# A graph network's edge GRU: part of its target rows gathered raw in the batch norm, the rest in slots by a fixed plan

## The chip, the cores and the metric

The program runs on one core of one Trainium2 chip. The metric is the time of one execution in microseconds of the device. The core's engines work side by side: TensorE (PE in the rows, its weight loads PEld), VectorE (DVE), ScalarE (ACT), GpSimd (POOL) and SyncE (SP, which only issues transfers). They meet at semaphores. GpSimd issues the indirect DMAs, which fetch or store rows by a list of row numbers.

## The reference, cut to what matters

Four graph layers are applied one after another to a table x of 100000 nodes x 128 floats, over the same 25000 edges (src, dst), sorted by dst. Each reads h = relu(layernorm(x)) and adds its result to x. The second layer ends in a batch norm over all nodes, and the third is a GRU whose input is the sum of messages that arrive at a node:

```
x = x + batch_norm(g)            # g: the second layer's sum, 100000 x 128; x after it is "x2"
h = relu(layernorm(x))
msg = h[src] @ W_msg.T + b_msg + embed[type]
messages = segment_sum(msg, dst)
x = x + gru_cell(messages, h)    # r, z, n gates; messages are zero where no edge arrives
h = relu(layernorm(x)) ...       # fourth layer
```

The batch norm is (g - mu) / sqrt(var + eps) * gamma + beta, with mu and var over the nodes; the kernel brings it to x2 = x1 + A * g + B, with A and B a row of 128 each that every node shares.

## The kernel before, in words

The edges are 200 tiles of 125 rows, worked on in 50 groups of four tiles (`TILE` = 4, `EP` = 125, so a group has 500 edges and an indirect DMA carries one tile's rows). Nodes are worked on in 196 groups of 512 rows. Each stage is a `Block`: every engine has its own program, written as a body per group with a software pipeline (`has(i - 3)` is the part that works on group i - 3), and all engines meet at a barrier at the end of a stage. `sweep` (L43) writes the first and last groups out and puts the middle into a loop of `unroll` groups; `every` (L1239) writes out all of them. `f.after(sem, g)` waits until the step of group g that raises `sem` is done, and `f.landed` until a DMA is.

The stages around the change, in order:

- **Batch norm** (L2414): SyncE streams the g half of each node row (512 of 1024 bytes of the table `XG`, which holds x1 and g side by side) through eight buffers, TensorE turns it, VectorE takes statistics. At the end A and B are made (L2485). GpSimd has no program there.
- **Dense GRU** (L2747): all nodes are treated as if no message arrived; it makes x2 and h of every node, stores them side by side in the table `X2H` (1 KB a row), and stores the GRU's output to `out`.
- **Messages** (L2494): GpSimd gathers h of the sources, four indirect DMAs a group (L2511); TensorE turns them and multiplies, ScalarE copies out of PSUM and stores, VectorE only makes one-hot rows of the edge types (L2534). Behind its last group GpSimd gathers x2 and h of the first two target groups (L2515).
- **Shared segments** (L2590, `share_segments`): sums of segments that cross a tile's border; GpSimd gathers two more target groups meanwhile.
- **Edge GRU** (L2593): the GRU again, for the nodes where edges arrive. TensorE turns h of the targets (L2720), adds the messages up with a selector (`add_up`), makes the gates (L2729 to L2732) and turns the new state back (L2738); VectorE makes the differences d, q and hnew (L2657 to L2667) and, five steps after the transposes, writes `out` = state + x2 (L2652, semaphore `fin`). It writes into one of four buffers, and so waits until the scatter of four groups earlier has landed. GpSimd scatters the rows to their nodes in `out` (L2640, helper L1261), and SyncE stores them for the next stage.
- **Leaving** (L2944): the fourth layer.

Target rows are held by `RowsAhead` (L1223): 16 slots, group g in slot g % 16. In the edge GRU (L2633) GpSimd first gathers groups 4 to 15, and then for each group waits for `fin`, gathers the group 16 later into the slot that came free, and scatters. Its whole program is one queue in this order.

Of the kernel before, what the change touches and what calls it, by code (L numbers as in the profile page):

```python
# [30 lines left out]
D = 128  # L31
# [2379 lines left out]
                sums[4](pe)  # L2411

def batch_norm(nc, m, a):  # L2414

    N = m.N
    n = -(-N // ROWS)
    with Phase(m, "BN") as P:
        g, st = P.slots("g", [128, TILE, D], count=8), P.sb("stats", [128, n * 6])  # L2420
        mv, c = P.sb("mv", [128, 2]), P.sb("c", [128, 8])
        s_in, s_T, s_s, s_v, s_a, s_r = P.sems("g_in", 8), P.sem("turned"), P.sem("stats"), P.sem("chain"), P.sem("sqrt"), P.sem("rows")
        rest = N - (n - 1) * ROWS

        def rows_of(i):
            count = rest if isinstance(i, int) and i == n - 1 else ROWS
            return m.XG[bass.ds(i * ROWS, count), D:2 * D].rearrange("(p j) f -> p j f", j=TILE), count // TILE

        with nc.Block() as block:
            @block.sync  # L2430
            def _(sp):
                def body(i, u, has):
                    f = Flow(sp, has)
                    f.after(s_T, i - 8)
                    rows, q = rows_of(i)
                    sp.dma_start(g[u][0:q], rows).then_inc(s_in[u], 16)

                sweep(sp, 0, n, n - 1, body, unroll=8, back=8, ahead=0, special=1)

            @block.tensor  # L2440
            def _(pe):
                def body(i, u, has):
                    f = Flow(pe, has)
                    f.landed(s_in, i, u)
                    f.after(s_s, i - 4)
                    q = rows_of(i)[1]
                    for j in range(TILE):
                        last = nc.tensor.transpose(m.bank[u % 4][:, j * q:(j + 1) * q], g[u][0:q, j, :], m.ident[0:q, 0:q])
                    last.then_inc(s_T, 1)

                sweep(pe, 0, n, n - 1, body, unroll=8, back=4, ahead=0, special=1)

                pe.wait_ge(s_v, 8)
                for k in range(2):
                    last = nc.tensor.matmul(m.bank[4][:, k * D:(k + 1) * D], c[:, 3 + k:4 + k].to_broadcast([128, 128]), m.ident[:],
                                            start=True, stop=True)
                last.then_inc(s_r, 1)

            @block.vector
            def _(dve):  # L2460
                def body(i, u, has):
                    f = Flow(dve, has)
# [24 lines left out]

            @block.scalar
            def _(act):
                act.wait_ge(s_v, 1)  # L2490
                nc.scalar.activation(c[:, 0:1], mv[:, 1:2], ACT.Sqrt, bias=m.col["eps"]).then_inc(s_a, 1)

def messages(nc, m, a, targets):  # L2494

    n = m.T // TILE
    with Phase(m, "G4") as P:
# [3 lines left out]
        hT, trow, one = P.slots("hT", [128, EG]), P.slots("types", [3 * TYPES, EG]), P.slots("onehot", [3 * TYPES, EG], BF16)  # L2501
        s_i, s_T, s_hT, s_m, s_one, s_v, s_hl = (P.sem(k) for k in ("idx", "T", "hT", "m", "onehot", "v", "firstlast"))
        s_g, s_ty, s_vo = (P.sems(k) for k in ("got", "types", "v_out"))
        P.s_pad = P.sem("pads")

        with nc.Block() as block:
            @block.gpsimd
            def _(pool):
                def body(i, u, f):
                    f.after(s_T, i - 4)  # L2510
                    gather(pool, f, rows_of_src, i, u, m.X2H.rearrange("n (k f) -> (n k) f", k=2), h_whole, s_g)  # L2511

                pool.wait_ge(s_i, 1)
                every(pool, n, body)
                targets.fetch(pool, 2)  # L2515

            @block.sync
            def _(sp):
# [9 lines left out]
            @block.vector  # L2528
            def _(dve):
                def body(i, u, has):  # L2530
                    f = Flow(dve, has)
                    f.landed(s_ty, i, u)
                    f.after(s_m, i - 4)
                    nc.vector.tensor_scalar(one[u][:], trow[u][:], m.type_id[:], None, ALU.is_equal).then_inc(s_one, 1)  # L2534

                clear_pads(nc, P, dve)
                sweep(dve, 0, n, n - 1, body, back=4, ahead=0, special=0)

            @block.scalar
            def _(act):  # L2540
# [17 lines left out]

                nc.scalar.activation(rows_of_src[:], m.i_src[:], ACT.Copy, scale=2.0, bias=1.0).then_inc(s_i, 1)
                pads_clear(P, act)  # L2560
                sweep(act, 0, n, n + 2, body, back=6, ahead=0, special=0)

            @block.tensor
            def _(pe):
# [22 lines left out]
                        first_last_sums(nc, m, V[v], i - 2).then_inc(s_hl, 1)  # L2587

                sweep(pe, 0, n, n + 1, body, back=4, ahead=0, special=0)
    share_segments(nc, m, "G4_shared", gpsimd=lambda pool: targets.fetch(pool, 2))  # L2590

def gru(nc, m, a, targets):  # L2593
# [2 lines left out]
    np_, W, span = EP, EG, EP  # L2596
    n = m.T // TILE
    with Phase(m, "B5") as P:
        x = [t[0:np_] for t in targets.whole]
        out_whole = P.slots("out", [128, TILE, D])  # L2600
        out = [o[0:np_] for o in out_whole]
        P.padded += [t[96:128] for t in out_whole]
# [12 lines left out]
        with nc.Block() as block:  # L2615
            @block.sync
            def _(sp):
# [6 lines left out]
                        f.after(s["fin"], i - 5)  # L2624
                        sp.dma_start(edge_rows(m.XD, i - 5), out_whole[v][:]).then_inc(s_o[v], 16)

                sweep(sp, -4, n, n + 4, body, unroll=16, back=5, ahead=4, special=0)
                finish(sp, s_o, n)

            @block.gpsimd  # L2630
            def _(pool):
                f = Flow(pool, lambda g: 0 <= g < n)
                for i in range(-10, n + 6):  # L2633
                    if f.has(i + 10) and i + 10 >= targets.fetched:
                        w = (i + 10) % 16
                        f.after(s["fin"], i - 6)
                        gather(pool, f, m.i_dst, i + 10, w, m.X2H, targets.whole, targets.landed)
                    if f.has(i - 6):
                        f.after(s["fin"], i - 6)
                        scatter(pool, f, m.i_dstf, i - 6, (i - 6) % 4, m.out, out_whole, s_sc)  # L2640
                finish(pool, s_sc, n, 64)

            @block.vector
            def _(dve):
                def body(i, u, has):
                    f = Flow(dve, has)
                    if has(i - 5):
# [1 line left out]
                        f.after(s["back"], i - 5)  # L2649
                        f.landed(s_o, i - 9, v)  # L2650
                        f.landed(s_sc, i - 9, v, 64)
                        nc.vector.tensor_tensor(out[v][:], bB[0:np_, :].rearrange("p (c f) -> p c f", c=TILE), x[(u - 5) % 16][:, :, 0:D], ALU.add)\  # L2652
                          .then_inc(s["fin"], 1)
                    if has(i - 3):
                        v = (u - 3) % 4
# [20 lines left out]
                        nc.vector.tensor_tensor(hnm[v % 2][:], rn[v % 2][:], bI[:, 0:W], ALU.add).then_inc(s["rn"], 1)  # L2676

                clear_pads(nc, P, dve)
                sweep(dve, -2, n, n + 4, body, unroll=16, back=9, ahead=2, special=0)

            @block.scalar
            def _(act):
# [23 lines left out]
                        f.after(s["q"], i - 5)  # L2706
                        nc.scalar.activation(z[v][:], bZ[:, 0:W], ACT.Sigmoid, bias=m.col["b_z"]).then_inc(s["z"], 1)

                sweep(act, 0, n, n + 4, body, unroll=16, back=9, ahead=0, special=0)

            @block.tensor
            def _(pe):
                def body(i, u, has):
                    f = Flow(pe, has)
                    if has(i):
                        w = u % 16
                        f.landed(targets.landed, i, w, 64)
                        f.after(s["hT"], i - 1)
                        for c in range(TILE):
                            last = nc.tensor.transpose(bT[:, c * span:(c + 1) * span], x[w][:, c, D:2 * D], m.ident[0:span, 0:span])  # L2720
                        last.then_inc(s["T"], 1)
                    if has(i - 1):
                        v = (u - 1) % 4
# [20 lines left out]
                sweep(pe, -1, n, n + 3, body, unroll=16, back=5, ahead=1, special=0)  # L2744

def gru_dense(nc, m, a):  # L2747
# [321 lines left out]
def network(nc, m, a):  # L3069

    with ExitStack() as ctx:
# [23 lines left out]
        third_layer(nc, m, a)  # L3095
        incoming(nc, m, a)
        self_and_incoming(nc, m, a)
        batch_norm(nc, m, a)
        gru_dense(nc, m, a)
        targets = RowsAhead(nc, m, "x2_and_h_of_targets", m.i_dst, m.X2H, 2 * D, 16)  # L3100
        messages(nc, m, a, targets)
        gru(nc, m, a, targets)
        targets.stack.close()
# [20 lines left out]
```

## Time and profile before

| what | us |
|---|---|
| median of 3 runs (lowest, highest) | 5491.69 (5487.5, 5491.9) |
| the profiled execution | 5490.66 |
| its span, first to last instruction | 5488.8 |
| batch norm, load stream to last statistics | 3141 to 3323 |
| dense GRU | 3336 to 4258 |
| messages | 4260 to 4531 |
| shared segments | 4531 to 4545 |
| edge GRU | 4545 to 5066 |
| leaving | 5066 to 5488 |

Times in the stages are microseconds from the span's start. Over the whole span TensorE is busy 80%, VectorE 66%, ScalarE 51% and GpSimd 65%, but these shares are averages over stages with different limits, so each stage is read by itself. In rows of groups the first number behind the bar is the busy time in us, the second the mean duration of one instruction in ns, and behind the next bar stands the idle time just before these instructions, with what ended it; "issue" there is time in which the engine waited for nothing that the profile shows.

### The profile page before, as it was taken

To read this page: it belongs to the slowest core of one execution; us is meant where nothing else is said; L and a number is where in the kernel's file an instruction comes from. 1 tells how busy PE (TensorE), PEld (TensorE's weight loads), DVE (VectorE), ACT (ScalarE), POOL (GpSimd) and SP (SyncE) were. 2 spreads that over 40 slices of the span, in tenths; PEclk is the share of its full clock that TensorE was granted. 3 is DMA by queue.
4 is the path that set the end of the run, shared out by engine and by line. 5 is a ranking of instruction groups with operands and counts; after the bars stand their busy time and mean duration, and the time that the engine had idled before them with its cause. 6 is when DMAs were issued, how large, how long until landed. Compare 5 with 4: busy or idle time off the path is not lost. (4 is left out here: it accounts for less than half of the span.)

```text
span 5488.8 us, 104268 instructions
## 1 busy us (share of the span) xinstructions
PE 4389.7 (80%) x24851; PEld 3275.7 (60%) x24851; DVE 3642.1 (66%) x13945; ACT 2802.7 (51%) x6163; POOL 3558.3 (65%) x3627
## 2 busy tenths in 40 slices
PE   6989887879899986347676478999999897775875
PEld 4657655548776875346555345666666794433874
DVE  7979876768667877443487378999999104444652
ACT  4668765768636855332111005888888223222431
POOL 5767575767406601757678605888887777776787
PEclk8999999999999998559999799999999558998987
DMA  6456586878698878546777598998997335443664
GB/s 211 160 164 206 191 245 207 278 234 291 238 317 269 288 267 272 153 152 229 235 165 146 80 290 248 286 285 281 285 285 254 106 115 167 140 142 106 143 115 63
DMA packets 713033, 1140.16 MB, mean 208 GB/s; under 512 B 103188, under 2 KB 373891, under 8 KB 712514
## 3 DMA queue, kind: packets, MB, share of 16 engines
q1 hardware_dynamic: 539086, 903.30, 50.8%
q0 software_dynamic: 134400, 161.92, 14.6%
q10 hardware_dynamic: 39348, 72.75, 3.6%
q8 instruction: 69, 1.13, 0.1%
q14 instruction: 130, 1.06, 0.1%
HBM read 626.38 MB, written 532.96 MB: 211 GB/s over the span
## 5 line engine op out<-in xcount | busy, mean ns | idle before, releaser
L1254 POOL DMA_INDIRECT G_V<-layer_rows,i_tb x400 | 377.9, 945 | 377.8 <-POOLq L284 227.1
L1278 PE MATMUL bank<-first_last_indicators,G_V 125*128 (+1 forms) x1600 | 273.3, 293 | 180.1 <-DVE G_V L2026 180.1
L2806 POOL TENSOR_TENSOR P_gA<-P_x,bn_scale 128x512 f32<-128x512 f32 x196 | 250.1, 1276 | 229.5 <-DMA P_x<-node_table 202.8
L2199 POOL DMA_INDIRECT out<-O_out,i_srcf x200 | 319.7, 1599 | 106.5 <-issue 52.1
L1278 PEld LDWEIGHTS bank<-first_last_indicators,G_V 125*128 125x128 f32 x1600 | 277.5, 261 | 184.3 <-issue 129.5
L1254 POOL DMA_INDIRECT G_x<-node_table,i_src x200 | 191.5, 957 | 299.2 <-POOLq L284 238.6
L2199 POOL DMA_INDIRECT node_table<-H_out,H_rows_of_src x200 | 322.1, 1610 | 96.4 <-issue 56.0
L2887 ACT ACTIVATE P_xh<-P_xh,P_nb,P_rs 128x128 f32<-128x128 f32 x784 | 320.3, 479 | 0.0
L1731 PE MATMUL bank<-B_S,B_V 127*128 127x125 f32 x2000 | 275.9, 282 | 43.8 <-DVE B_S L1707 32.6
L2812 POOL TENSOR_TENSOR P_d<-P_hT,P_n 128x512 f32<-128x512 f32 x196 | 249.1, 1271 | 58.3 <-ACT P_n L2882 54.4
L1731 PEld LDWEIGHTS bank<-B_S,B_V 127*128 127x128 f32 x2000 | 251.7, 197 | 54.5 <-issue 44.5
L3054 PE MATMUL bank<-O_L,O_eq 125*125 125x128 f32 x1592 | 219.3, 305 | 76.8 <-ACT O_out L3017 71.5
L1707 DVE TENSOR_SCALAR B_S<-bank,dst_keys,inverse_degree_dst 127x125 f32<-127x125 f32 x800 | 269.6, 400 | 9.3 <-PE bank L1696 4.3
L3054 PEld LDWEIGHTS bank<-O_L,O_eq 125*125 125x125 f32 x1592 | 211.6, 217 | 83.2 <-ACT O_out L3017 47.7
L1261 POOL DMA_INDIRECT node_table<-B_xg,i_dstf x200 | 194.9, 975 | 95.4 <-issue 55.4
L1254 POOL DMA_INDIRECT x_of_sources<-x,i_src x200 | 189.5, 948 | 101.8 <-ACT A_h_src L1378 52.0
L1254 POOL DMA_INDIRECT x_and_h_of_targets<-x_and_h,i_dst x200 | 206.0, 1030 | 74.1 <-issue 60.3
L1254 POOL DMA_INDIRECT x_of_targets<-x,i_dst x200 | 188.7, 943 | 100.9 <-issue 60.0
L2937 PEld LDWEIGHTS bank<-P_x,ident 128*128 128x128 f32 x1568 | 209.4, 194 | 68.6 <-issue 63.3
L1146 POOL DMA_INDIRECT positions_of_targets<-es_posf,es_i_position x200 | 199.7, 999 | 75.8 <-issue 57.3
L1261 POOL DMA_INDIRECT out<-B_out,i_dstf x200 | 201.6, 1008 | 60.9 <-issue 60.6
L1254 POOL DMA_INDIRECT lookup_row<-degree_and_position,es_i_row x200 | 189.7, 949 | 78.4 <-issue 60.3
(480 smaller groups left out, 13975.6 us busy)
## 6 DMA issues: line engine op xcount, KB each, us to landing
P_x<-node_table SPq DMA_DIRECT2D x196, 512.0 KB
x_and_h<-P_xh SPq DMA_DIRECT2D x195, 512.0 KB
B_V<-values SPq DMA_DIRECT2D x250, 256.0 KB, 3.0
BN_g<-node_table SPq DMA_DIRECT2D x195, 256.0 KB
out<-P_out SPq DMA_DIRECT2D x195, 256.0 KB
node_table<-G_xg SPq DMA_DIRECT2D x95, 512.0 KB
values<-G_V SPq DMA_DIRECT2D x150, 256.0 KB
node_table<-lookup_xg SPq DMA_DIRECT2D x52, 512.0 KB
```

Source lines behind the costliest of these rows:

```text
L1146: pool.indirect_dma_start(out=PLACES, out_offset=index_of(i_position, i, c), in_=posf[:, i * TILE + c:i * TILE + c + 1], in_offset=None, b ...
L1254: pool.indirect_dma_start(out=rows[u][:, c, :], out_offset=None, in_=table, in_offset=index_of(index, i, c)).then_inc(landed[u], 16)
L1261: pool.indirect_dma_start(out=table, out_offset=index_of(index, i, c), in_=rows[u][:, c, :], in_offset=None, bounds_check=table.shape[0] - ...
L1278: last = nc.tensor.matmul(m.bank[7][:, bass.ds((i * TILE + c) * 2, 2)], V[0:EP, c, :], m.ind[0:EP, bass.ds(i * TILE + c, 1), :].rearrange( ...
L1707: last = nc.vector.tensor_scalar(S[u][:, cs], bank[0:EP + 2, cs], m.kext[0:EP + 2, t], m.inv_d[0:EP + 2, t], ALU.is_equal, ALU.mult)
L1731: last = nc.tensor.matmul(bank[:, cs], V[u][0:EP + 2, c, :], S[u][:, cs], start=True, stop=True)
L2199: pool.indirect_dma_start(out=table, out_offset=index_of(index, i, c), in_=out[u][:, c, :], in_offset=None, bounds_check=table.shape[0] - ...
L2806: nc.gpsimd.tensor_tensor(t[v % 2][:], x[v][:, :, D:2 * D], m.Arow[:].unsqueeze(1).to_broadcast([128, TILE, D]), ALU.mult)\
L2812: nc.gpsimd.tensor_tensor(dT[v % 2][:], hT[v][:], nT[v][:], ALU.subtract).then_inc(s["d"], 1)
L2887: last = nc.scalar.activation(h[(u - 3) % 8][:, j, :], x2[(u - 3) % 8][:, j, :], ACT.Relu, scale=rs[v][:, j:j + 1], bias=nb[v][:, j:j + 1])
L2937: last = nc.tensor.matmul(bX[:, c * D:(c + 1) * D], m.ident[:], x[v][:, c, 0:D], start=False, stop=True, skip_group_check=True)
L3054: last = nc.tensor.matmul(to, same, rows, start=(k == 0), stop=(k == len(own) - 1))
```

## The change

`RowsAhead` with its 16 slots is no longer used for x2 and h of the targets; `TargetSlots` takes its place, with 16 kept slots and 4 free ones. In the batch norm GpSimd gathers the raw rows (x1 and g, from `XG`) of the target groups 0, 3, 6, ... 45 into the kept slots, 64 indirect DMAs (`fetch_raw`). In the messages `TargetRows` makes x2 and h of these rows in place: every third step VectorE multiplies by A, adds B, adds both, and takes the layer norm's statistics; ScalarE takes the root and writes h with four ReLUs. The other 34 groups are still gathered from `X2H`: four of them (1, 2, 4, 5) in the messages and the shared segments as before, and 30 in the edge GRU, where a plan made when the program is written says for every step j which group is gathered after `fin` of j into the next slot that came free, at most eight groups ahead. Step 0 gathers group 7, step 1 group 8, step 2 group 10, and so on; of three steps two gather, until step 41. GpSimd's scatter of group j follows the gather of step j. In the edge GRU the programs of VectorE and TensorE are now written out for all groups, as are those of VectorE and ScalarE in the messages, and the loops of SyncE and ScalarE in the edge GRU have 4 groups where they had 16.

```diff
 def batch_norm(nc, m, a, targets):
...
+            @block.gpsimd
+            def _(pool):
+                targets.fetch_raw(pool)
...
+class TargetSlots:
+    KEPT, EVERY, FREE, LEAD = 16, 3, 4, 8
+
+    def __init__(self, nc, m):
+        n = m.T // TILE
+        self.nc, self.m, self.stack = nc, m, ExitStack()
+        self.kept = [self.tile(f"kept{k}") for k in range(self.KEPT)]
+        self.landed = m.sems("x2_and_h_landed", self.KEPT + self.FREE)
+        self.slot, self.use = {}, {}
+        uses, free = [0] * (self.KEPT + self.FREE), list(range(self.KEPT, self.KEPT + self.FREE))
+        for k in range(self.KEPT):
+            self.take(k * self.EVERY, k, uses)
+        self.gathered = [g for g in range(n) if g not in self.slot]
+        self.behind = {j: [] for j in range(-1, n)}
+        ahead = list(self.gathered)
+        for j in range(-1, n):
+            if j >= 0:
+                free.append(self.slot[j])
+            while ahead and free and (ahead[0] <= j + self.LEAD or j < 0):
+                g = ahead.pop(0)
+                self.take(g, free.pop(0), uses)
+                self.behind[j].append(g)
...
+    def gather(self, pool, g, table, whole):
+        for c in range(TILE):
+            pool.indirect_dma_start(out=whole[self.slot[g]][:, c, :], out_offset=None, in_=table, in_offset=index_of(self.m.i_dst, g, c))\
+                .then_inc(self.landed[self.slot[g]], 16)
+
+    def fetch_raw(self, pool):
+        for k in range(self.KEPT):
+            self.gather(pool, k * self.EVERY, self.m.XG, self.kept)
+
+    def fetch(self, pool, first, end):
+        for g in self.behind[-1][first:end]:
+            self.gather(pool, g, self.m.X2H, self.whole)
+
+    def wait(self, eng, g):
+        eng.wait_ge(self.landed[self.slot[g]], 64 * self.use[g])
...
+class TargetRows:
...
+    def values(self, dve, k):
+        if self.has(k):
+            nc, m, f = self.nc, self.m, Flow(dve, self.has)
+            x, g = self.rows(k)
+            self.targets.wait(dve, k * self.targets.EVERY)
+            nc.vector.tensor_tensor(self.t[k % 2][:], g, m.Arow[0:EP, :].unsqueeze(1).to_broadcast([EP, TILE, D]), ALU.mult).then_inc(self.s_t, 1)
+            nc.vector.tensor_tensor(x, x, m.Brow[0:EP, :].unsqueeze(1).to_broadcast([EP, TILE, D]), ALU.add).then_inc(self.s_b, 1)
+            f.after(self.s_t, k)
+            f.after(self.s_b, k)
+            nc.vector.tensor_tensor(x, x, self.t[k % 2][:], ALU.add).then_inc(self.s_x2, 1)
+            f.after(self.s_x2, k)
+            self.ln.stats(dve, f, k, k % 4, [x[:, c, :] for c in range(TILE)])
...
+    def roots(self, act, k):
+        if self.has(k):
+            self.ln.root(Flow(act, self.has), k, k % 4)
+
+    def scales(self, dve, k):
+        if self.has(k):
+            self.ln.finish(Flow(dve, self.has), k, k % 4)
+
+    def hidden(self, act, k):
...
+            f.after(self.ln.s_nb, k)
+            self.ln.relu(h, [x[:, c, :] for c in range(TILE)], k % 4).then_inc(self.s_h, 1)
...
 messages: gpsimd
-                targets.fetch(pool, 2)
+                targets.fetch(pool, 0, 2)
 messages: vector
-                sweep(dve, 0, n, n - 1, body, back=4, ahead=0, special=0)
+                for i in range(n):
+                    body(i, i % 4, lambda g: 0 <= g < n)
+                    if i % 3 == 0:
+                        rows.values(dve, i // 3)
+                    if i % 3 == 2:
+                        rows.scales(dve, i // 3)
 messages: scalar
-                sweep(act, 0, n, n + 2, body, back=6, ahead=0, special=0)
+                for i in range(n + 3):
+                    body(i, i % 4, lambda g: 0 <= g < n)
+                    if i % 3 == 1:
+                        rows.roots(act, i // 3)
+                    if i % 3 == 0:
+                        rows.hidden(act, i // 3 - 1)
...
 gru: gpsimd
-                for i in range(-10, n + 6):
-                    if f.has(i + 10) and i + 10 >= targets.fetched:
-                        w = (i + 10) % 16
-                        f.after(s["fin"], i - 6)
-                        gather(pool, f, m.i_dst, i + 10, w, m.X2H, targets.whole, targets.landed)
-                    if f.has(i - 6):
-                        f.after(s["fin"], i - 6)
-                        scatter(pool, f, m.i_dstf, i - 6, (i - 6) % 4, m.out, out_whole, s_sc)
+                for i in range(n):
+                    f.after(s["fin"], i)
+                    for g in targets.behind[i]:
+                        targets.gather(pool, g, m.X2H, targets.whole)
+                    scatter(pool, f, m.i_dstf, i, i % 4, m.out, out_whole, s_sc)
 gru: vector
-                sweep(dve, -2, n, n + 4, body, unroll=16, back=9, ahead=2, special=0)
+                for i in range(-2, n + 5):
+                    body(i, i % 4, lambda g: 0 <= g < n)
 gru: tensor
-                        w = u % 16
-                        f.landed(targets.landed, i, w, 64)
+                        targets.wait(pe, i)
 network
-        batch_norm(nc, m, a)
+        targets = TargetSlots(nc, m)
+        batch_norm(nc, m, a, targets)
         gru_dense(nc, m, a)
-        targets = RowsAhead(nc, m, "x2_and_h_of_targets", m.i_dst, m.X2H, 2 * D, 16)
+        targets.open_free()
         messages(nc, m, a, targets)
```

## Rows read from the trace of the kernel before

**Rows 1.** Windows: stretch, its us, busy us of each engine (instructions), clock, DMA share, GB/s.
```profile
3141.00:3323.00 182.00, 129.66 (x784) 83.96 (x784) 136.36 (x196) 0.00 (x0) 0.00 (x0) 0.97 1.12 282
4260.00:4531.00 271.00, 253.02 (x1200) 230.77 (x1200) 26.85 (x54) 59.57 (x101) 198.18 (x208) 0.50 0.38 111
4545.00:5066.00 521.00, 384.30 (x1400) 213.85 (x1400) 235.44 (x504) 155.33 (x250) 392.53 (x384) 0.91 0.45 142
4548.00:4561.00 13.00, 8.71 (x28) 6.57 (x29) 3.52 (x16) 2.35 (x4) 9.65 (x12) 0.50 0.95 300
```

**Rows 2.** Waits, GRU, 4612 to 4968: total us, times, longest.
```profile
DVE B_out L2652 <- DMA out<-B_out,i_dstf: 193.6, 33, 6.4
```

**Rows 3.** Groups of GpSimd and VectorE, GRU, 4612 to 4968.
```profile
L1254 POOL DMA_INDIRECT x_and_h_of_targets<-x_and_h,i_dst x133 | 141.4, 1063 | 40.5 <-issue 40.5
L1261 POOL DMA_INDIRECT out<-B_out,i_dstf x135 | 134.7, 998 | 41.1 <-issue 41.1
L2657 DVE TENSOR_TENSOR B_d<-B_hT,B_n 128x500 f32<-128x500 f32 x33 | 22.1, 670 | 0.0
```

**Rows 4.** Timeline of the GRU: start us, us, engine, line, operation, idle before.
```profile
4545.97 0.94 POOL L1254 DMA_INDIRECT x_and_h_of_targets<-x_and_h,i_dst  x1 [3.80 <-POOLq L284]
...
4587.46 0.69 DVE L2652 TENSOR_TENSOR B_out<-bank,x_and_h_of_targets 125x512 f32<-125x512 f32 x1
4594.53 0.68 DVE L2652 TENSOR_TENSOR B_out<-bank,x_and_h_of_targets 125x512 f32<-125x512 f32 x1
...
4612.41 1.02 POOL L1261 DMA_INDIRECT out<-B_out,i_dstf  x1 [0.30 <-issue]
...
5054.18 0.98 POOL L1261 DMA_INDIRECT out<-B_out,i_dstf  x1 [0.30 <-issue]
```

**Rows 5.** Groups of the messages, 4300 to 4500.
```profile
L1254 POOL DMA_INDIRECT G_h<-x_and_h,G_rows_of_src x159 | 151.5, 953 | 48.5 <-issue 48.5
...
L2553 ACT ACTIVATE G_V<-bank 125x512 f32<-125x512 f32 x40 | 23.9, 597 | 83.4 <-PE bank L2582 83.4
...
L2534 DVE TENSOR_SCALAR G_onehot<-G_types,type_id 27x500 bf16<-27x500 f32 x40 | 20.3, 507 | 181.6 <-PE bank L2582 181.6
```

**Rows 6.** Timeline of the messages' end.
```profile
4511.55 0.94 POOL L1254 DMA_INDIRECT G_h<-x_and_h,G_rows_of_src  x1 [0.30 <-issue]
...
4515.05 1.07 PE L2571 MATMUL bank<-ident,G_h 125*128 125x125 f32 x4
```

**Rows 7.** DMA view, 4260 to 4548: queue, packets, MB, share; issues, us to landing.
```profile
q0 software_dynamic: 7168, 15.22, 20.8%
...
G_h<-x_and_h,G_rows_of_src POOLq DMA_INDIRECT x200, 2.6
```

**Rows 8.** Waits of the batch norm, 3150 to 3310.
```profile
PE bank L2448 <- DMA BN_g<-node_table: 44.0, 172, 1.5
```

**Rows 9.** DMA view of the batch norm, 3141 to 3323: rate in 40 slices, queue.
```profile
GB/s 139 279 291 292 280 284 293 290 290 289 291 291 290 290 290 290 291 290 290 290 290 290 290 291 290 290 290 290 290 290 290 290 290 290 290 290 290 290 290 117
...
q1 hardware_dynamic: 103130, 51.21, 111.9%
```

**Rows 10.** Groups of GpSimd, end of the GRU, 4973 to 5056.
```profile
L1261 POOL DMA_INDIRECT out<-B_out,i_dstf x62 | 64.0, 1031 | 18.9 <-issue 18.6 <-DMA out<-B_out,i_dstf 0.3
```

**Rows 11.** Timeline of ScalarE, start of the last stage.
```profile
5070.57 1.28 ACT L1362 ACT_TABLE_LOAD   x1 [37.48 <-DVE O_ln_mv L1356]
5071.86 0.30 ACT L1362 ACTIVATE O_ln_sd<-O_ln_mv,bias_columns 125x4 f32<-125x4 f32 x1
...
5074.01 1.63 ACT L1378 ACTIVATE O_h<-O_x,O_ln_nb,O_ln_rs 125x128 f32<-125x128 f32 x4
```

**Rows 12.** DMA view of the GRU, 4548 to 5066.
```profile
q0 software_dynamic: 15232, 34.50, 22.5%
```

**Rows 13.** DMA view of a layer stage, 1500 to 1650.
```profile
DMA packets 25910, 46.65 MB, mean 311 GB/s; under 512 B 2883, under 2 KB 14409, under 8 KB 25907
```

**Rows 14.** Groups of VectorE, last stage, 5066 to 5480.
```profile
L1352 DVE BATCH_NORM_STATS2 O_ln_st<-O_x 125x6 f32<-125x128 f32 x200 | 43.3, 279 | 0.5 <-DMA O_x<-x_of_dst 0.5
```

**Rows 15.** Timeline of GpSimd in a step of the GRU.
```profile
4653.23 1.33 POOL L1254 DMA_INDIRECT x_and_h_of_targets<-x_and_h,i_dst  x1 [0.30 <-issue]
...
4663.90 1.34 POOL L1254 DMA_INDIRECT x_and_h_of_targets<-x_and_h,i_dst  x1 [0.30 <-issue]
```

More of the change, by code:

```diff
@@ L2411, in _, with batch_norm @@
                 sums[4](pe)
-def batch_norm(nc, m, a):
+def batch_norm(nc, m, a, targets):
     N = m.N
@@ L2491, in _, with take, tile, open_free @@
                 nc.scalar.activation(c[:, 0:1], mv[:, 1:2], ACT.Sqrt, bias=m.col["eps"]).then_inc(s_a, 1)
+class TargetSlots:
[19 more added lines that the diff above has]
+                self.behind[j].append(g)
+    def take(self, g, slot, uses):
+        uses[slot] += 1
+        self.slot[g], self.use[g] = slot, uses[slot]
+    def tile(self, name):
+        return self.stack.enter_context(self.nc.sbuf_tensor("x2_and_h_" + name, [128, TILE, 2 * D], F32))
+    def open_free(self):
+        self.whole = self.kept + [self.tile(f"free{k}") for k in range(self.FREE)]
+    def gather(self, pool, g, table, whole):
[10 more added lines that the diff above has]
+        eng.wait_ge(self.landed[self.slot[g]], 64 * self.use[g])
+    def rows(self, g):
+        return self.whole[self.slot[g]][0:EP]
@@ new lines, with __init__, has, rows @@
+class TargetRows:
+    def __init__(self, nc, m, P, targets):
+        self.nc, self.m, self.targets = nc, m, targets
+        self.ln = Norm(nc, m, P, TILE, name="x2")
+        self.t = P.slots("gA", [EP, TILE, D], count=2)
+        self.s_t, self.s_b, self.s_x2, self.s_h = (P.sem(k) for k in ("gA", "x1_shifted", "x2", "h_of_targets"))
+    def has(self, k):
+        return 0 <= k < self.targets.KEPT
+    def rows(self, k):
+        whole = self.targets.kept[k]
+        return whole[0:EP, :, 0:D], whole[0:EP, :, D:2 * D]
+    def values(self, dve, k):
[17 more added lines that the diff above has]
+    def hidden(self, act, k):
+        if self.has(k):
+            f = Flow(act, self.has)
+            x, h = self.rows(k)
+            f.after(self.ln.s_nb, k)
+            self.ln.relu(h, [x[:, c, :] for c in range(TILE)], k % 4).then_inc(self.s_h, 1)
@@ L2503, in messages @@
         s_g, s_ty, s_vo = (P.sems(k) for k in ("got", "types", "v_out"))
+        rows = TargetRows(nc, m, P, targets)
         P.s_pad = P.sem("pads")
@@ L2589, in _ @@
                 sweep(pe, 0, n, n + 1, body, back=4, ahead=0, special=0)
-    share_segments(nc, m, "G4_shared", gpsimd=lambda pool: targets.fetch(pool, 2))
+    share_segments(nc, m, "G4_shared", gpsimd=lambda pool: targets.fetch(pool, 2, 4))
 def gru(nc, m, a, targets):
@@ L2598, in gru @@
     with Phase(m, "B5") as P:
-        x = [t[0:np_] for t in targets.whole]
         out_whole = P.slots("out", [128, TILE, D])
@@ L2625, in body @@
                         sp.dma_start(edge_rows(m.XD, i - 5), out_whole[v][:]).then_inc(s_o[v], 16)
-                sweep(sp, -4, n, n + 4, body, unroll=16, back=5, ahead=4, special=0)
+                sweep(sp, -4, n, n + 4, body, back=5, ahead=4, special=0)
                 finish(sp, s_o, n)
@@ L2651, in body @@
                         f.landed(s_sc, i - 9, v, 64)
-                        nc.vector.tensor_tensor(out[v][:], bB[0:np_, :].rearrange("p (c f) -> p c f", c=TILE), x[(u - 5) % 16][:, :, 0:D], ALU.add)\
+                        nc.vector.tensor_tensor(out[v][:], bB[0:np_, :].rearrange("p (c f) -> p c f", c=TILE), targets.rows(i - 5)[:, :, 0:D], ALU.add)\
                           .then_inc(s["fin"], 1)
@@ L2707, in body @@
                         nc.scalar.activation(z[v][:], bZ[:, 0:W], ACT.Sigmoid, bias=m.col["b_z"]).then_inc(s["z"], 1)
-                sweep(act, 0, n, n + 4, body, unroll=16, back=9, ahead=0, special=0)
+                sweep(act, 0, n, n + 4, body, back=9, ahead=0, special=0)
             @block.tensor
@@ L2715, in body @@
                     if has(i):
-                        w = u % 16
-                        f.landed(targets.landed, i, w, 64)
+                        targets.wait(pe, i)
                         f.after(s["hT"], i - 1)
                         for c in range(TILE):
-                            last = nc.tensor.transpose(bT[:, c * span:(c + 1) * span], x[w][:, c, D:2 * D], m.ident[0:span, 0:span])
+                            last = nc.tensor.transpose(bT[:, c * span:(c + 1) * span], targets.rows(i)[:, c, D:2 * D], m.ident[0:span, 0:span])
                         last.then_inc(s["T"], 1)
@@ L2742, in body @@
                         add_up(nc, m, f, i + 1, (u + 1) % 4, V, S, bA[(u + 1) % 2], s_V, s_sel, s_agg)
-                sweep(pe, -1, n, n + 3, body, unroll=16, back=5, ahead=1, special=0)
+                for i in range(-1, n + 4):
+                    body(i, i % 4, lambda g: 0 <= g < n)
 def gru_dense(nc, m, a):
```

## The prediction

> **What bounds the kernel now.** These three are what the diff touches.
>
> In the GRU the waits then name the limit: VectorE's write of `out` sits idle 193.6 us in 33 steps until a scatter of four groups earlier has landed [rows 2]. The scatters come from GpSimd's queue, which never waits: only the issue gap of 0.305 us (40.5 us over 133) stands between its DMAs [rows 3]. Four gathers and four scatters make a step, 4 x (1.063 + 0.305) + 4 x (0.998 + 0.305) = 10.7 us; before the scatters pile up, `out` was written 7.06 us apart [rows 4]. So the GRU is bound by its count of indirect DMAs, and the pace of the arithmetic, 7.06 us, comes next.
>
> In the messages two limits nearly coincide. GpSimd needs 4 x (0.953 + 0.305) = 5.03 us a group [rows 5], and TensorE ends with it: the last transposes start at 4515.05, just when the last gather, issued from 4511.55 [rows 6] and 0.94 + 2.6 us later landed [rows 7], is there. Whatever lengthens GpSimd's gathers there lengthens the stage. In the batch norm TensorE waits for loads 172 times [rows 8], and the load stream stands at 290 GB/s from end to end [rows 9].
>
> **GRU: gathers removed.** Of the 46 groups gathered in this stage 30 remain: sixteen come from the kept slots, and four still come early. But the order changes too. Before, twelve groups are gathered from 4545.97 while the pipeline fills, and the first scatter follows at 4612.41 [rows 4]; now nothing is gathered until `fin` of group 0, written at 4587.46 + 0.69, and GpSimd idles the first 42 us. From 4588.2 it has 30 steps with gather and scatter at 10.7 and 20 with a scatter alone. The latter cost 4 x (1.031 + 0.305) = 5.34 us, from the tail where only scatters run [rows 10]. Sum 321 + 107 = 428 us, so the last scatter ends at 5016.2, where it now ends at 5054.18 + 0.98 = 5055.2 [rows 4]: -39 us. The 11 us from there to the next stage stay.
>
> Does GpSimd starve? Group j+8 is gathered after `fin` of j, and its own `fin` is needed eight steps later, 8 x 428 / 50 = 68 us. The path is 5.4 us of issuing, 2.6 us of landing, and five steps of 7.06 or 35 us from transposes to `fin`: 43 us. So VectorE may pause, GpSimd does not. Its steps go 10.7, 10.7, 5.3, a mean of 8.9, above 7.06: the bound stays. If VectorE stretched no DMA (0.94 and 0.98 us each) a full step would be 10.1, a scatter step 5.1, and the gain 60; for waits that fall badly I allow a gain of only 33.
>
> Two small things at the head: the first sigmoid now finds the square root's table in place and needs a load, 1.28 us where the trace shows one [rows 11], so up to 1.3 late; the DMA engines, 0.95 busy there [rows 1], lose twelve groups of gathers, perhaps 3 us gained. I take 0 for both together, with -3 and +1.3 as ends. The loops written out on VectorE and TensorE, and the shorter loops elsewhere, I cost at nothing: VectorE has 193.6 us of waiting over it [rows 2]. Without that cover the trace has no row for it; an instruction stream that came late would show as idle time on TensorE, and would count only beyond 8.9 - 7.06 us a step.
>
> **Batch norm: gathers added.** 64 indirect DMAs take GpSimd 64 x 1.26 = 81 us of a stage of 182 in which it has nothing else, so their issue is hidden; it would show only if it more than doubled. Their bytes are not hidden: 64 x 128 rows x 1 KB = 8.39 MB into engines already full. By the stream's own pace that is 8.39 / 290 = 28.9 us. By packet time: in the GRU the queue of gathers and scatters spends 22.5% of 518 us on 34.5 MB, 3.38 us a MB [rows 12], so 28.3 us; in the messages 20.8% of 288 us on 15.22 MB [rows 7], 33 us. But the batch norm's packet time, 111.9% of 182 us [rows 9], is 1.12 times its wall time, which turns 28.3 into 25. Below, nothing: a layer stage carries 311 GB/s in the mean [rows 13], the stage would need 290 + 46 in that room, and if it had it the gathers would be free. I take 25 (0 to 33), near the GRU's row, which has the same 1 KB rows. The dense GRU between uses none of this.
>
> **Messages: x2 and h added.** Per kept group VectorE gets three tensor-tensors of 125x512 (0.67 us each [rows 3]), four statistics (0.9 us in all [rows 14]) and four aggregates and two small products, some 0.7 us more by my estimate: 3.6 us, sixteen times 58 us. ScalarE gets a root and four ReLUs, 0.30 + 1.63 us [rows 11], together 31 us. VectorE waits 181.6 of 200 us, and ScalarE some 2 us in each step before its copy of the values [rows 5] and about as much before its copy of the transposes. So both are hidden, with the next copy in ScalarE's queue behind them and TensorE waiting for that only 4 us later; uncovered, ScalarE's part would be the 31 us.
>
> Not hidden is what VectorE does to GpSimd. In the GRU a gather takes 1.063 us against 0.953 in the messages, a scatter 0.998 against an undisturbed 0.98 [rows 3 to 5]: 0.50 us a step, in which VectorE runs three tensor-tensors with both inputs in SBUF (d, q, hnew, 2.0 us). A kept group brings three alike, so 16 x 0.50 = 8 us, with no slack at the end of the stage. Bounds: 0, and 16 x 2.0 = 32 if each holds GpSimd throughout.
>
> The Trainium skill ("SBUF — State Buffer", Who interferes with whom) says that a VectorE instruction with two SBUF inputs and a GpSimd instruction that reads SBUF keep each other out for the whole instruction. The trace agrees only in part: 0.50 of 2.0 us was lost. By the page alone the sum would end above the time before, as in B.
>
> **Sum.** -39 + 25 + 8 = -6 us. The profiled execution took 5490.66 us (span 5488.8 and 1.9 around it), 1.0 below the median of 5491.69; so 5484.7 by its own account, some 5485 as a median.
>
> **The rivals.** A: the batch norm hides the gathers. For it: GpSimd idle, and 311 GB/s elsewhere; against it: 290 flat, and a DMA share above one. -39 + 8 = -31, 5460. The Trainium skill ("DMA: Bandwidth & Descriptors", Where 436 GB/s comes from) puts a core's HBM limit at some 358 GB/s. By that, 290 would leave room and A would hold; the flat row speaks against it.
>
> B, the other side: the tensor-tensors hold GpSimd for their whole length. Sixteen times 2.0 us in the messages is +32, and -39 + 25 + 32 = +18, 5509. It decides from a stretch of 25 us there, 1.6 a kept group, since that makes the sum +11. For it: single gathers of 1.34 us in the GRU [rows 15]; against it: the mean loss is a quarter of that. The page on SBUF named above describes this mechanism.
>
> C: the change doesn't do what it says. Gathers with a lead of eight groups come late, the loop through `fin` sets the GRU's period, and half the gain is lost: -20 + 25 + 8 = +13, 5504. Against it: 43 us of path for 68.
>
> **How the numbers follow.** A measurement of this kernel tells about 0.2%, 11 us, from no change. Forecast 70%, its own range 5473 to 5497: below -11 us 0.24, within 0.43, above 0.03. A 17%, all faster. B 8% and C 5%, all slower. Faster 0.24 + 0.17 = 0.41, same 0.43, slower 0.03 + 0.08 + 0.05 = 0.16. The range reaches from A to C, 5461 to 5505, with about 0.2 outside.
>
> **What would show it.** Batch norm: the stage 25 us longer, at 290 GB/s or a little more; at 182 us A holds. Messages: some 279 us, gathers of 1.0 us in the mean; 300 us means B. GRU: first scatter at the first `fin`, VectorE's wait for scatters still the longest, the last scatter 428 us after the first; GpSimd waiting for `fin` in mid-stage means C. I am wrong altogether if the gathers hold back the batch norm's own end, or if the written-out loops slow an engine.

## The result and the profile after

The changed kernel takes 5476.28 us in the median of 8 runs (5469.21 to 5488.18), the kernel before 5493.23 in 8 runs beside them. The ratio is 0.9973, 95% interval 0.9964 to 0.9982: about 15 us faster, where I forecast 5485 and 6 us. The profiled executions differ by the same amount, with spans of 5488.8 and 5474.1 us. Cut at the first load or gather of a stage, or at the first clearing of its buffers, they give:

| stretch | before, us | after, us | forecast | measured |
|---|---|---|---|---|
| up to the first load of g | 3141.6 | 3139.2 | 0 | -2.4 |
| batch norm | 190.8 | 215.2 | +25 | +24.4 |
| dense GRU | 928.9 | 928.7 | 0 | -0.2 |
| messages and shared segments | 284.3 | 292.8 | +8 | +8.5 |
| edge GRU | 521.1 | 476.2 | -39 | -44.9 |
| leaving | 422.2 | 421.9 | 0 | -0.3 |

The windows of after answer to [rows 1]: stretch, its us, busy us of PE, PEld, DVE, ACT, POOL (instructions), clock, DMA share, GB/s.

```profile
3139.00:3344.00 205.00, 153.58 (x780) 98.89 (x780) 135.59 (x194) 0.00 (x0) 60.79 (x64) 0.80 1.11 291
4282.50:4561.00 278.50, 255.75 (x1200) 232.30 (x1200) 80.45 (x262) 88.39 (x182) 206.70 (x208) 0.50 0.36 108
4575.50:5051.50 476.00, 372.93 (x1400) 215.21 (x1400) 235.87 (x504) 155.42 (x251) 328.44 (x320) 0.91 0.44 137
```

GpSimd has 60.79 us of work in the batch norm, where it had none, and 64 us less in the GRU. In the messages VectorE went from 26.85 to 80.45 us, which costs no time by itself; GpSimd went from 198.18 to 206.70 with the same 208 instructions, and that stretches the stage.

The DMA view of the batch norm (3139 to 3354) answers to [rows 9]: the rate in 40 slices, then queue, packets, MB, share of 16 engines.

```profile
GB/s 159 309 311 310 307 310 307 306 309 305 310 305 311 305 308 303 287 292 288 287 289 287 290 291 290 290 290 290 290 290 290 290 291 290 290 290 290 237 0 0
...
q1 hardware_dynamic: 103130, 51.21, 92.7%
q0 software_dynamic: 3072, 8.39, 13.3%
```

The rate is 307 while the gathers run and falls back to the old 290 when they end, in the 17th slice: the added bytes share full DMA engines with the stream, with a small bonus.

GpSimd's and VectorE's timeline in the GRU answers to [rows 4].

```profile
4613.82 0.69 DVE L2776 TENSOR_TENSOR B_out<-bank,x_and_h_kept 125x512 f32<-125x512 f32 x1
```
```profile
4614.77 1.14 POOL L2539 DMA_INDIRECT x_and_h_kept<-x_and_h,i_dst  x1 [42.05 <-DVE B_out L2776]
...
4620.09 1.02 POOL L1261 DMA_INDIRECT out<-B_out,i_dstf  x1 [0.31 <-issue]
...
5039.48 0.98 POOL L1261 DMA_INDIRECT out<-B_out,i_dstf  x1 [0.30 <-issue]
```

GpSimd waits 42.05 us for the first `fin`, and from there its chain runs 425.7 us to the end of the last scatter, 5040.46. I had said 428. The waits of the stage (4575 to 5060: total us, times, longest) answer to [rows 2], and here the picture is another than the one I expected:

```profile
DVE B_rn L2797 <- PE bank L2856: 198.2, 50, 10.0
...
PEld bank L2844 <- DMA x_and_h_kept<-x_and_h,i_dst: 41.0, 14, 5.5
PE bank L2844 <- DMA x_and_h_kept<-x_and_h,i_dst: 38.4, 14, 5.4
...
DVE B_out L2776 <- DMA out<-B_out,i_dstf: 2.9, 1, 2.9
```

VectorE's wait for scatters, 193.6 us before, is one wait of 2.9. In its place TensorE waits for gathered rows (L2844), and VectorE for TensorE. GpSimd's queue (4575 to 5052) is without a gap all the same: behind the 42.1 us of the head nearly all its idle time is issue, as in [rows 3].

```profile
L1261 POOL DMA_INDIRECT out<-B_out,i_dstf x200 | 208.9, 1044 | 61.0 <-issue 60.1 <-DMA out<-B_out,i_dstf 0.6 <-DVE B_out L2776 0.3
L2539 POOL DMA_INDIRECT x_and_h_kept<-x_and_h,i_dst x72 | 71.4, 991 | 63.7 <-DVE B_out L2776 42.1 <-issue 21.6
L2539 POOL DMA_INDIRECT x_and_h_free<-x_and_h,i_dst x48 | 48.2, 1004 | 14.6 <-issue 14.6
```

### The profile page after: what moved, and what is told of

Its sections match the earlier page's. It is cut to its first block and busy times, and to the rows that moved or that the text cites. A ratio compares the mean times of both kernels' runs of the same rounds, so it can differ in the third digit from the quotient of the medians.

```text
span 5474.1 us, 104438 instructions
## 1 busy us (share of the span) xinstructions
PE 4412.0 (81%) x24851; PEld 3300.3 (60%) x24851; DVE 3695.7 (68%) x14153; ACT 2834.6 (52%) x6245; POOL 3567.8 (65%) x3627
## 5 line engine op out<-in xcount | busy, mean ns | idle before, releaser
L1731 PE MATMUL bank<-B_S,B_V 127*128 127x125 f32 x2000 | 279.3, 284 | 42.1 <-DVE B_S L1707 32.2
L1254 POOL DMA_INDIRECT G_h<-x_and_h,G_rows_of_src x200 | 199.1, 996 | 67.7 <-issue 60.7
```

Of the source, the lines that this page charges most:

```text
L1254: pool.indirect_dma_start(out=rows[u][:, c, :], out_offset=None, in_=table, in_offset=index_of(index, i, c)).then_inc(landed[u], 16)
L1731: last = nc.tensor.matmul(bank[:, cs], V[u][0:EP + 2, c, :], S[u][:, cs], start=True, stop=True)
```

## Experiments

My theory was the prediction's: bytes in full DMA engines in the batch norm, VectorE's tensor-tensors in the messages, GpSimd's count of indirect DMAs in the GRU. After the result one rival was added: that rows which come late to TensorE now set the GRU's length. Stage lengths in us, cut as above, one profiled execution each; the time is that execution's, or a median where five or six were timed:

| run | batch norm | messages | GRU | time |
|---|---|---|---|---|
| changed kernel | 215.2 | 292.8 | 476.2 | 5476.3 (8) |
| 1 half rows | 205.5 | 290.6 | 475.0 | 5464.1 |
| 2 no products | 215.6 | 284.0 | 473.0 | 5465.4 |
| 3 no hidden | 215.7 | 292.6 | 472.1 | 5475.5 |
| 4 eight free slots | 215.1 | 292.1 | 461.9 | 5463.0 (5) |
| 5 twelve kept, twelve free | 209.6 | 292.2 | 460.6 | 5463.4 (5) |
| 6 rows in PSUM | 215.4 | 284.5 | 474.9 | 5471.9 |
| 7 two half rows | 220.4 | 291.0 | 474.1 | 5484.2 |
| 8 lead of five | 215.5 | 296.1 | 694.1 | 5703.2 |
| 9 runs 5 and 6 together | 209.3 | 284.6 | 458.6 | 5450.4 (6) |
| 10 lead of thirteen | 215.7 | 294.0 | 478.0 | 5486.5 |
| 11 two buffers | 215.5 | 292.3 | 474.0 | 5477.6 |

A stage that a run leaves alone shows the noise: the GRU 472 to 476, the messages 290.6 to 296.1. The code ahead of the batch norm, which no run touches, ended anywhere from 3139 to 3157 us, so stages are compared and not single times.

**Batch norm: runs 1 and 7.**

```diff
+        halves = self.m.XG.rearrange("n (k f) -> (n k) f", k=2)
-            self.gather(pool, k * self.EVERY, self.m.XG, self.kept)
+            for c in range(TILE):
+                pool.indirect_dma_start(out=self.kept[k][:, c, 0:D], out_offset=None, in_=halves, ...)   # run 7: once for each half
```

> The batch norm gathers 512 bytes of each of the 64 x 128 rows instead of 1 KB (x1's half alone; VectorE's first product then reads that half in place of g, so x2 and h are wrong values, and all other work is as in the changed kernel). Theory, the bytes weigh because the DMA engines are full: half of the 24.5 us goes, so the stage from the first load of g to the first load of the dense GRU takes some 203 us (it was 190.7 before and 215.2 after the change). Rival, each row or each indirect DMA has its price whatever its size, or GpSimd's issue counts: the stage stays at 213 to 216 us.

> Each kept row comes in two gathers of 512 bytes in place of one of 1 KB (both from the table's halves by the same index, so the values are wrong): the bytes are as in the changed kernel, the gathers are 128 in place of 64. Bytes alone: the batch norm stays at 215 us. Split as the run with 512 bytes of each row suggests (9.7 of 24.5 us came back with half the bytes, so 19.4 by the bytes and 5.1 by 64 gathers): 220. A price per row or per gather alone: 235 or more. GpSimd's issue, 128 x 1.26 = 161 us, is hidden in all of them.

Half the bytes in the same 64 gathers cost 14.7 us in place of 24.4; the same bytes in 128 gathers of half rows 29.6. (Half of the cost, as I expected of run 1, would be 12.2.) So neither the gather nor the row is the price by itself, and the bytes are most of it. The DMA view of run 1's batch norm says how:

```profile
GB/s 135 300 292 291 291 291 290 289 291 290 290 292 289 289 292 290 289 291 290 290 290 290 290 290 290 290 290 290 290 290 290 291 290 290 290 290 291 171 0 0
...
q0 software_dynamic: 2048, 4.20, 7.2%
```

With rows of 512 bytes the rate stays at 290, and 4.20 MB / 290 is 14.5 us (run 7: 8.40 / 290 = 29.0). Only rows of 1 KB lift it to 307. The three times also fit the split expected of run 7, some 19.4 us by the bytes and 5 for each 64 gathers; a price per row and one per gather can't be told apart by them. Twelve kept groups (runs 5 and 9) cost 18.5 to 18.8 us, three quarters of 24.4.

One more rival stands in the rows. TensorE's granted clock in the batch norm fell from 0.97 to 0.80, and it fell while the gathers run. The first 84 us before and the first 86 after:

```profile
3141.00:3225.00 84.00, 58.87 (x349) 38.47 (x349) 60.15 (x87) 0.00 (x0) 0.00 (x0) 0.94 1.10 281
3139.00:3225.00 86.00, 67.53 (x252) 43.62 (x252) 43.33 (x62) 0.00 (x0) 60.79 (x64) 0.53 1.08 299
```

From 3150 to 3225 SyncE's loads waited for TensorE once, for 0.8 us, and TensorE itself waited for loads 45 times; the DMA engines moved more in a second than before, not less; and run 7, with a clock of 0.80 in its first 54 us and 0.98 in the next 100, is the longer one. No run held the clock alone.

**Messages: runs 2, 3 and 6.** Run 2 takes out the three tensor-tensors, run 3 ScalarE's part, run 6 moves one input of each tensor-tensor to PSUM:

```diff
+        self.t = [b[0:EP, :].rearrange("p (c f) -> p c f", c=TILE) for b in m.bank[5:7]]
+        self.A, self.B = (m.bank[4][0:EP, k * D:(k + 1) * D].unsqueeze(1).to_broadcast([EP, TILE, D]) for k in range(2))
...
+            nc.vector.tensor_tensor(self.t[k % 2], g, self.A, ALU.mult).then_inc(self.s_t, 1)
+            nc.vector.tensor_tensor(x, x, self.B, ALU.add).then_inc(self.s_b, 1)
+            nc.vector.tensor_tensor(x, x, self.t[k % 2], ALU.add).then_inc(self.s_x2, 1)
```

> The three tensor-tensors that VectorE runs for each kept group in the messages are left out (x2 of the kept groups stays the raw x1; statistics, root, ReLUs and the loops as written out stay). Theory, they stretch GpSimd's gathers: messages and shared segments go from 292.9 us back to 284 to 286, and the mean gather of h from 0.99 to 0.95 us. Rival, ScalarE's added work or the written-out loops make the 8.6 us: the stages stay at 291 to 294 us, and the gathers at 0.99.

> The root and the four ReLUs of ScalarE and the two small products behind the root on VectorE are left out for the kept groups (their h stays the raw g); the three tensor-tensors and the statistics stay. Theory, ScalarE's part is hidden: messages and shared segments stay at 290 to 294 us. Rival, ScalarE's 31 us (the next copy waits behind them) make the 8.6 us: 284 to 286 us.

> The rows A and B and the product A * g of the kept groups stand in PSUM in place of SBUF in the messages, so that each of the three tensor-tensors reads one input from SBUF and one from PSUM; same work, same instructions. Theory, GpSimd's gathers are stretched by VectorE instructions with both inputs in SBUF: messages and shared segments 284 to 286 us, the mean gather of h 0.95 us, execution some 5468. Rival, any VectorE instruction of that length stretches them, or their writes do: 291 to 294 us and 0.99.

Without the tensor-tensors the stage is back at 284.0 (284.3 before the change); without ScalarE's part it stays at 292.6. Run 6 does all the work and still takes 284.5. GpSimd's gathers of h in the changed kernel, in run 2 and in run 6 (busy us, mean ns of one):

```profile
L1254 POOL DMA_INDIRECT G_h<-x_and_h,G_rows_of_src x200 | 199.1, 996 | 67.7 <-issue 60.7 <-ACT G_rows_of_src L2682 7.0
```
```profile
L1254 POOL DMA_INDIRECT G_h<-x_and_h,G_rows_of_src x200 | 190.6, 953 | 67.7 <-issue 60.7 <-ACT G_rows_of_src L2676 7.0
```
```profile
L1254 POOL DMA_INDIRECT G_h<-x_and_h,G_rows_of_src x200 | 190.9, 954 | 67.7 <-issue 60.6 <-ACT G_rows_of_src L2690 7.0
```

And the first of the three tensor-tensors, in the changed kernel and in run 6:

```profile
L2584 DVE TENSOR_TENSOR G_gA<-x_and_h_kept,bn_scale 125x512 f32<-125x512 f32 x16 | 10.7, 672 | 0.0
```
```profile
L2591 DVE TENSOR_TENSOR bank<-x_and_h_kept,bank 125x512 f32<-125x512 f32 x16 | 10.8, 676 | 0.0
```

It takes as long in either form; only the place of its operands differs, and GpSimd's 8.2 us come and go with it. (The first of the three then also writes to PSUM; the other two still write to SBUF.)

How the 8.5 us come about can be read gather by gather. In the changed kernel 16 of the 200 gathers, one for each kept group, take 1.22 to 2.36 us, and each of them ends 0.02 to 0.03 us behind the third tensor-tensor. The 172 that no tensor-tensor overlaps take 0.95 in the mean, and so do the 12 that were 0.37 us or more under way when one began. One of the 16 and the gather behind it (timeline of the changed kernel):

```profile
4310.55 2.36 POOL L1254 DMA_INDIRECT G_h<-x_and_h,G_rows_of_src  x1 [0.30 <-issue]
...
4310.81 0.67 DVE L2584 TENSOR_TENSOR G_gA<-x_and_h_kept,bn_scale 125x512 f32<-125x512 f32 x1
...
4311.41 0.67 DVE L2585 TENSOR_TENSOR x_and_h_kept<-x_and_h_kept,bn_shift 125x512 f32<-125x512 f32 x1
...
4312.18 0.69 DVE L2588 TENSOR_TENSOR x_and_h_kept<-x_and_h_kept,G_gA 125x512 f32<-125x512 f32 x1
...
4313.21 0.94 POOL L1254 DMA_INDIRECT G_h<-x_and_h,G_rows_of_src  x1 [0.30 <-issue]
```

So GpSimd isn't slowed a little by each tensor-tensor: one gather is held until the three are through, and the loss, 0.27 to 1.41 us a kept group, depends on where they meet it. The noise of the stage goes with it: 290.6 us where the mean gather took 985 ns (run 1), 296.1 where it took 1012 (run 8).

**GRU: runs 4, 5 and 11.** More free slots let GpSimd gather in the 42 us at the head. `KEPT, EVERY, FREE, LEAD` become 16, 3, 8, 13 in run 4 and 12, 4, 12, 16 in run 5, and

```diff
+        nT = P.slots("n", [128, W], count=2) * 2     # S and agg likewise, with their waits two groups earlier
...
+                targets.fetch(pool, 4, targets.FREE)
                 for i in range(n):
                     f.after(s["fin"], i)
```

> Eight free slots in place of four (S, agg and n of the edge GRU have two buffers in place of four, to make room), so that GpSimd gathers four groups more at the head of the edge GRU, where it waits some 38 us for the first fin, and 26 groups in place of 30 behind it, up to 13 groups ahead. Theory, the stage is bound by GpSimd's count of indirect DMAs behind the first fin: 4 x 5.35 = 21 us less, 476 to 455 us from the clearing of out's pads to the next stage, or 459 if gathers at the head hold back the first fin by the 4.2 us that it came earlier in the changed kernel; execution about 5457 us. Rival, TensorE's waits for rows or the chain through VectorE set the pace by now: the stage stays above 468 us.

> Twelve kept slots (every fourth group, 48 gathers in the batch norm in place of 64) and twelve free ones, with the buffers of S, agg and n halved as in the run with eight free slots; GpSimd gathers eight groups at the head of the edge GRU and 26 behind it, up to 16 ahead. Theory (bytes in the batch norm, a stretch per kept group in the messages, GpSimd's count of DMAs behind the first fin in the GRU): batch norm 215 - 6 = 209 us, messages and shared segments 292.5 - 2 = 290.5, GRU some 462 as with eight free slots, since 26 gathers stay behind the first fin and the head's 41 us just hold 8 x 5.35 = 43 us of gathers; execution some 8 us below the run with eight free slots, 5455. Rival, more gathers at the head hold the first fin back further (45 us and more): the GRU above 466 and the execution 5460 or more.

> The changed kernel with two buffers in place of four for S, agg and n in the edge GRU, the edit that made room for more slots, alone. It waits for nothing new that comes late (the readers are done a step earlier): GRU 472 to 476 us. If it holds the GRU back, over 478, and then the runs with more slots lost that much by it.

Run 11 shows that the halved buffers cost nothing. Run 4 was timed at a ratio of 0.9956 (0.9942 to 0.9969), run 5 at 0.9937 (0.9924 to 0.9951). In run 4 the GRU takes 461.9, some 12 to 14 us less, where I expected 17 to 21. Its GpSimd (4580 to 5042):

```profile
L1261 POOL DMA_INDIRECT out<-B_out,i_dstf x200 | 209.3, 1046 | 61.0 <-issue 60.0 <-DMA out<-B_out,i_dstf 0.6 <-DVE B_out L2778 0.3
L2539 POOL DMA_INDIRECT x_and_h_free<-x_and_h,i_dst x72 | 72.4, 1005 | 25.4 <-issue 21.6 <-POOLq L284 3.7
L2539 POOL DMA_INDIRECT x_and_h_kept<-x_and_h,i_dst x48 | 49.1, 1022 | 36.4 <-DVE B_out L2778 22.1 <-issue 14.3
```

Its wait for the first `fin` fell to 22.1 us and no other came, so the stage is bound as the theory says. Two things ate the rest: the first `fin` comes 41.5 us after the stage's start, as it did before, and not 37.9 to 39.7 as in the nine kernels that gather nothing at the head; and a DMA of GpSimd lasts 1034 ns in the mean of these 320, against 1026 in the changed kernel and 1011 in run 3, which over the 304 behind the head is 2 to 7 us. The mean differs by the DMAs that a tensor-tensor with both inputs in SBUF (d, q, hnew) overlaps, as in the messages: 129 of 1110 ns in run 4, 128 of 1061 in run 3, where all others take 982 and 978. Why they meet at worse moments in run 4 stays open. In run 5 the head is full and batch norm and GRU came out as expected; the messages did not get shorter with twelve kept groups (292.2, expected 290.5), which lies within their noise. Its median, 5463.4 us, is above the 5455 that I expected, and no lower than run 4's; but the kernel before, timed beside each, took 5495.45 beside run 5 and 5488.37 beside run 4. By the ratios run 5 is some 10 us below run 4, with intervals that overlap.

**GRU: runs 8 and 10.** One number each, `LEAD` 8 to 5 and to 13.

> Target groups are gathered in the GRU at most five steps ahead in place of eight. By my path of 43 us (5.4 of issuing, 2.6 of landing, 35 from transposes to fin) five steps of 8.6 us leave no slack: the loop through fin begins to set the period, GpSimd waits for fin in mid-stage, and the GRU takes 490 us or more (it took 472 to 476 with eight). If the path counts for less than I think, the GRU stays at 472 to 476 and GpSimd waits only before its first gather.

> The changed kernel with groups gathered up to 13 steps ahead in place of eight, four free slots as before, so that GpSimd does the same DMAs in another order. Theory, GpSimd's queue alone sets the GRU's length, and TensorE's waits for rows (some 79 us in 28 waits in the changed kernel) only say that rows come just in time: GRU 472 to 476 us as with eight, TensorE's waits for rows mostly gone, and VectorE's wait for scatters the longest again. Rival, late rows cost time: the GRU 460 us or less.

Run 10: 478.0 us, no gain, and the waits moved back as the theory says (4575 to 5060; the one row is VectorE's for scatters, the other TensorE's for rows):

```profile
DVE B_out L2776 <- DMA out<-B_out,i_dstf: 146.1, 34, 6.1
```
```profile
PE bank L2844 <- DMA x_and_h_free<-x_and_h,i_dst: 0.6, 1, 0.6
```

So TensorE's waits for rows in the changed kernel cost nothing. Run 8 lost 218 us, far beyond "490 or more". Its timeline, one step:

```profile
4802.09 0.68 DVE L2776 TENSOR_TENSOR B_out<-bank,x_and_h_free 125x512 f32<-125x512 f32 x1
4803.05 1.17 POOL L2539 DMA_INDIRECT x_and_h_free<-x_and_h,i_dst  x1 [1.24 <-DVE B_out L2776]
...
4809.86 1.09 PE L2844 MATMUL bank<-ident,x_and_h_free 125*128 125x125 f32 x4 [7.90 <-DMA x_and_h_free<-x_and_h,i_dst]
...
4817.35 0.60 PE L2862 MATMUL bank<-ident,B_hnew 128*125 128x128 f32 x4
...
4818.97 0.68 DVE L2776 TENSOR_TENSOR B_out<-bank,x_and_h_kept 125x512 f32<-125x512 f32 x1
4819.93 1.17 POOL L2539 DMA_INDIRECT x_and_h_kept<-x_and_h,i_dst  x1 [6.63 <-DVE B_out L2776]
```

From one `fin` to the next are 16.9 us (so it is in two of three steps; 7.1 us in the third, whose group five steps on is a kept one), and everything between them is one loop: the gather, its landing, the transposes of those rows, the gates, the turning back, `fin`. TensorE's program has the transposes of group i ahead of the turning back of group i - 4. So the `fin` of j + 1 stands behind the rows of j + 5, which wait for the `fin` of j.

**Together: run 9.**

> Twelve kept and twelve free slots, and A, B and the product in PSUM: both earlier edits together. If they add up, batch norm 209.5, messages and shared segments 284.5 and GRU 461 us: against the changed kernel's 215.2, 292.8 and 476.2 that is 29 us less, 5476 - 29 = 5447. If the shorter messages only bring the head's gathers into another wait, the GRU gives some of it back and the execution stays above 5455.

The edits add up: 5450.43 us (5444.59 to 5454.95, 6 runs), ratio to the kernel before 0.9927 (0.9913 to 0.9941), 26 us below the changed kernel's median.

## Why the prediction came out as it did

The direction and the mechanisms of all three terms were right; the total missed by 9 us, 5.9 of them in the GRU and 2.4 in code that the change leaves alone, which is chance. The forecast's middle, 6 us, lay within the 11 that I called no change; the measured 15 lie in the part of its own range to which I had given 0.24.

- **Batch norm, +25, measured +24.4.** The packet time divided by 1.12 gave the right size; the gathers' packet time itself came out at 13.3% of 215 us, 28.6 for 28.3. Rival A is out: 290 was full for this stream. The Trainium skill ("DMA: Bandwidth & Descriptors", Where 436 GB/s comes from) would have left room up to 358 GB/s; the best slice here is 311.
- **Messages, +8, measured +8.5.** Run 2 shows that the tensor-tensors make it, run 3 that ScalarE's 31 us are hidden; the loops written out, which run 2 keeps, cost nothing there. Rival B had the mechanism and not its size: GpSimd is held, but only one gather for each kept group, and only for what is left of the three tensor-tensors behind its own 0.95 us, 8.5 us in all, 0.53 a kept group and not 2.0. So the 0.50 us a step that I took over from the GRU was a mean of hits and misses and no slowing of every DMA; that it fitted to half a microsecond is partly luck, as the same work took 6 to 12 us more than 284.3 in the other runs that have all 16 groups of it. The Trainium skill ("SBUF — State Buffer", Who interferes with whom) also says that a VectorE instruction with at most one SBUF input stays out of GpSimd's way. Run 6 agrees, 954 ns against 996.
- **GRU, -39, measured -44.9.** The mis-sized term. GpSimd's chain measured 425.7 for 428. The head was the larger part: I had put the DMA engines' relief at 0, at most 3 us, and the first `fin` came 4.1 us earlier (41.98 to 37.87; 2.3 to 4.1 in the nine kernels without gathers there). The runs with four or eight groups gathered at the head have it at 40.1 to 41.5 again, and run 11 clears their halved buffers, so the missing gathers bring most of that, though run 9's 40.1 lies only 0.4 above the nine; which of the head's loads they hold back was not tried. The table load that I expected there came, and the head was shorter all the same.
- **"VectorE's wait for scatters still the longest"** failed. Eight steps of lead deliver rows just in time, TensorE waits for them, and VectorE then finds its scatters done. Run 10 moves the wait back without a gain, so I had named the wrong thing to look for, and the bound was right all the same.
- **"Does GpSimd starve?"** had the right answer from a wrong loop. I set a path of 43 us against eight steps. Run 8 shows a loop of 16.9 us that spans the lead less four steps. With eight that is four steps, 4 x 8.6 = 34 us, so rival C has some 17 us of slack and not 25; with five it is one step, and the GRU collapses.

## What to carry to other kernels

Where one engine's queue of DMAs sets a stage, count its instructions and move some into the stage's idle head first; which wait the others show says little about the bound. A gather's lead counts only as far as it exceeds the steps by which its consumer stands ahead of its releaser in an engine's queue (four here). Before gathers are moved into a stage whose load rate is flat, price them by their bytes at that rate. Beside GpSimd DMAs on the critical path, give VectorE's two-input instructions one operand in PSUM. That was tried in the messages alone; in the GRU d, q and hnew still have both inputs in SBUF.

## What the runs showed of the hardware

- Rows of 1 KB gathered beside a stream of 512-byte pieces lift the rate from 290 to 307 GB/s; rows of 512 bytes leave it at 290.
- A GpSimd indirect DMA that is in its first 0.26 us, or starts, while VectorE runs tensor-tensors of 125x512 with both inputs in SBUF was held to the end of three in a row (16 gathers of 1.22 to 2.36 us, where others take 0.95); one that was 0.37 us under way wasn't. With one input in PSUM nothing shows (954 ns in the mean, run 6).
- TensorE's granted clock was 0.53 in the batch norm's first 86 us with 1 KB rows gathered beside the loads, 0.94 without them; the loads waited for TensorE 0.8 of 75 us there.
